# The prologue of a fused cross-attention and mixture-of-experts kernel is reordered

## The diff under test

The first 128 columns of the query weights are requested on the SP queue ahead of the context rows, where the ScalarE queue requested them, behind `vec_t`. The keys of the first pair, for both norms, go into one misc bank, and are written back by one unit of work. The final value of the latents is made on ScalarE and not on VectorE. VectorE takes the statistics of the second half of the context after its share of the first half is normalised; the normalising of the rows is dealt to ScalarE, VectorE and GpSimd (15 tiles, two of them tokens). The maxima are cut by chunks of 512 columns as the transposes leave them, in the order 1, 0, 2, 3, and the first four need only the context's `g`. The value weights are loaded, multiplied and copied in two groups of four pairs, and stand between `weigh` and the maxima; the high parts of the other query weights are made on ScalarE in two parts. The scores wait for the split of their own tiles only, and part of GpSimd's low parts (the query weights from pair 2, the last two groups of rows) moves into the body, to steps 2, 5 and 8. The idle matmuls that fill gaps of TensorE are placed anew (11 at the start, 2 before and 2 after the shift, none before `weigh`).

```diff
@@ -51,8 +51,10 @@
 COL_CHUNKS = -(-COLS // 512)
 HEAD = [slice(0, DH), slice(DH, P)]
 NT = PAIRS * KT
-MAXW = COLS // 4 // 2 * 2
-MAXR = -(-(SC - 3 * MAXW) // 2) * 2
+MAXR = -(-(COLS - 3 * 512) // 2) * 2
+FIRST_CHUNKS = (1, 0, 2, 3)
+WQ_PARTS = [slice(P, 2 * P), slice(2 * P, PAIRS * P)]
+LATE_ROWS = {5: 2, 8: 3}
 LAG = 6
...
-WARM_LATENTS, WARM_KEYS, WARM_ROWS, WARM_WEIGHED = 9, 2, 4, 2
+WARM_LATENTS, WARM_KEYS, WARM_ROWS, WARM_SHIFT = 11, 4, 2, 2
 CTX_HALVES = [(LATS, LATS + FULL // 2), (LATS + FULL // 2, KT)]
-ACT_ROWS = [range(LATS, LATS + 3), range(KT - 3, KT)]
-DVE_ROWS = [range(LATS + 3, LATS + FULL // 2), range(LATS + FULL // 2, KT - 3)]
-VALUE_PARTS = H // 4
-FIRST_PIECE = 4
+ACT_ROWS = [(2, 3), (10, 11), (12, 13)]
+DVE_ROWS = (4, 5, 6)
+POOL_ROWS = [(7,), (8, 9), (14,)]
+VALUE_STEPS = [("vw", 0, 0), ("vw", 0, 1), ("m1", 0), ("m1", 1), ("vw", 1, 0), ("vw", 1, 1), ("m1", 2), ("m1", 3),
+               ("m2", 0), ("m2", 1), ("m2", 2), ("m2", 3)]
+VALUE_AT = {step: n + 1 for n, step in enumerate(VALUE_STEPS)}
 KEY_PAIRS = [(0, 1), (1, 4), (4, PAIRS)]
 LATENT_SHIFT = {(0, 5 + step): (0, step) for step in range(4)} | {
     (p - 1 + late, k): (p, step) for p in range(1, PAIRS) for step, (late, k) in enumerate([(0, 11), (0, 12), (1, 1), (1, 6)])}
...
 FIRST_MAX = [("max", 0, j) for j in range(16)]
 BODY = [u for p in range(PAIRS) for _, us in sorted(slot_uses(p).items()) for u in us if u[0] != "m2"]
 EXPERTS = [("yt", 0), ("yt", 1), ("logits",), ("wt",), ("total",), ("back", 0), ("back", 1)]
...
@@ -369,9 +376,11 @@
         def twice(w):
             return w[:].rearrange("p (h o n) -> p h o n", h=2, o=2)
-        def value_bank(j):
-            return (o_ps[:, 1, :], score[:, SBANKS - 1, :], score[:, 0, :], score[:, 1, :])[j % VALUE_PARTS if j < 2 * VALUE_PARTS else 0]
+        def value_bank(step):
+            if step[0] == "vw":
+                return (o_ps[:, 1, :], score[:, SBANKS - 1, :])[step[2]] if step[1] == 0 else score[:, step[2], :]
+            return o_ps[:, 1 if step[0] == "m2" else (1, 0, 1, 0)[step[1]], :]
         block = ctx.enter_context(nc.Block())
...
@@ -380,18 +389,21 @@
             sp.dma_start(x_in[:, :, :], a["x"].rearrange("(p t) d -> p t d", t=QT)).then_inc(x_got, 16)
             half = FULL // 2
             rows = a["ctx"][0:FULL * P, :].rearrange("(p t) d -> p t d", t=FULL)
+            sp.dma_start(wq_raw[:, 0:P], a["wq_t"][:, 0:P]).then_inc(first_wq_in, 16)
             sp.dma_start(rows_in[:, LATS:LATS + half, :], rows[:, 0:half, :]).then_inc(rows_got, 16)
             sp.dma_start(rows_in[:, LATS + half:KT - 1, :], rows[:, half:FULL, :]).then_inc(rest_got, 16)
             sp.dma_start(rows_in[0:REST, KT - 1, :], a["ctx"][FULL * P:SC, :]).then_inc(rest_got, 16)
             sp.wait_ge(rest_got, 32)
-            sp.dma_start(wv[:, :, :], a["wv"]).then_inc(value_in, 16)
-            sp.dma_start(wo_t[:, :, :], a["wo_t"]).then_inc(value_in, 16)
+            for g in range(2):
+                pairs = slice(4 * g, 4 * g + 4)
+                sp.dma_start(wv[:, pairs, :], a["wv"][:, pairs, :]).then_inc(value_in[g], 16)
+                sp.dma_start(wo_t[:, pairs, :], a["wo_t"][:, pairs, :]).then_inc(value_in[g], 16)
             sp.dma_start(wk_t[:, P:], a["wk_t"][:, P:]).then_inc(wk_in, 16)
             sp.dma_start(wq_raw[:, P:], a["wq_t"][:, P:]).then_inc(wq_in, 16)
             sp.dma_start(router_t[:, :], a["router_t"]).then_inc(router_in, 16)
-            sp.wait_ge(value_copied, VALUE_PARTS)
-            sp.wait_ge(wq_split, 1)
+            sp.wait_ge(value_copied, VALUE_AT["vw", 1, 1])
+            sp.wait_ge(wq_split, 2)
             sp.dma_start(late_raw[:, :, :], a["units"][:, READY:UNITS, :]).then_inc(late_in, 16)
             sp.wait_ge(cols_split, COL_CHUNKS)
...
@@ -440,21 +447,32 @@
             chain(nc.gpsimd.tensor_tensor(lat_b[:], lat_w[:], b2, ALU.mult))
             nc.gpsimd.tensor_tensor(lat_b[:], lat_b[:], cond, ALU.add)
             chain(nc.gpsimd.tensor_tensor(lat_w[:], lat_w[:], w2, ALU.mult))
+            pool.wait_ge(var_done, 1)
+            nc.gpsimd.tensor_tensor(rstd[:, 0:LATS], token_var[:], minus_half[:, 0:LATS], ALU.pow).then_inc(rstd_done, 1)
             nc.gpsimd.tensor_scalar(q_affine[:, 0:1], lat_w[:], Q_SCALE, None, ALU.mult)
+            nc.gpsimd.tensor_scalar(q_affine[:, 1:2], lat_b[:], Q_SCALE, None, ALU.mult).then_inc(affine_done, 1)
             nc.gpsimd.tensor_tensor(less_bias[:], lat_b[:], bias1, ALU.subtract)
-            nc.gpsimd.tensor_scalar(q_affine[:, 1:2], lat_b[:], Q_SCALE, None, ALU.mult).then_inc(affine_done, 1)
             chain(nc.gpsimd.tensor_scalar(t2k[:], fold_base[:], lat_w[:], None, ALU.mult))
             nc.gpsimd.tensor_copy(t2k[:, 0:1], less_bias[:]).then_inc(t2k_done, 1)
-            for h, (lo, hi) in enumerate(CTX_HALVES):
+            pool.wait_ge(rows_ready, 1)
+            nc.gpsimd.tensor_copy(rows_in[:, 0:LATS, 1:D], normed2[:, :, 1:D]).then_inc(token_rows, 1)
+            def spread_of(h):
+                lo, hi = CTX_HALVES[h]
                 pool.wait_ge(var_done, 2 + h)
                 chain(nc.gpsimd.tensor_tensor(rstd[:, lo:hi], rstd[:, lo:hi], minus_half[:, lo:hi], ALU.pow))
                 nc.gpsimd.tensor_tensor(shrunk[:, lo:hi], shrunk[:, lo:hi], rstd[:, lo:hi], ALU.mult).then_inc(rstd_done, 1)
-                if h == 0:
-                    pool.wait_ge(rows_ready, 1)
-                    nc.gpsimd.tensor_copy(rows_in[:, 0:LATS, 1:D], normed2[:, :, 1:D]).then_inc(token_rows, 1)
+            def normalise(group):
+                for k in POOL_ROWS[group]:
+                    r = rows_of(k)
+                    ins = nc.gpsimd.tensor_scalar(rows_in[0:r, k, 1:D], rows_in[0:r, k, 1:D], mean[0:r, k:k + 1], rstd[0:r, k:k + 1],
+                                                  ALU.subtract, ALU.mult)
+                ins.then_inc(pool_rows, 1)
+            spread_of(0)
+            normalise(0)
             chain(nc.gpsimd.tensor_scalar(t2[:], fold_base[:], lat_w[:], None, ALU.mult))
...
+            normalise(2)
             for j in range(COL_CHUNKS):
                 pool.wait_ge(cols_copied, j + 1)
                 c = columns(j)
                 nc.gpsimd.tensor_tensor(cols_lo[:, c], cols_in[:, c], cols_hi[:, c].bitcast(F32), ALU.subtract).then_inc(cols_split, 1)
-            for g, (lo, hi) in enumerate(GROUPS):
+            def queries_weight_low(part):
+                pool.wait_ge(others_wq_high, part + 1)
+                w = WQ_PARTS[part]
+                nc.gpsimd.tensor_tensor(wq_lo[:, w], wq_raw[:, w], wq_hi[:, w].bitcast(F32), ALU.subtract).then_inc(wq_split, 1)
+            def rows_low(g):
+                lo, hi = GROUPS[g]
                 pool.wait_ge(high_set, g + 1)
                 if hi == KT:
                     hi = KT - 1
                     nc.gpsimd.tensor_tensor(rows_lo[0:REST, hi, :], rows_in[0:REST, hi, :], rows_hi[0:REST, hi, :].bitcast(F32), ALU.subtract)
                 nc.gpsimd.tensor_tensor(rows_lo[:, lo:hi, :], rows_in[:, lo:hi, :], rows_hi[:, lo:hi, :].bitcast(F32),
                                         ALU.subtract).then_inc(rows_split, 1)
-                if g == 0:
-                    pool.wait_ge(others_wq_high, 1)
-                    nc.gpsimd.tensor_tensor(wq_lo[:, P:], wq_raw[:, P:], wq_hi[:, P:].bitcast(F32), ALU.subtract).then_inc(wq_split, 1)
+            queries_weight_low(0)
+            rows_low(0)
+            rows_low(1)
             pool.wait_ge(cols_split, COL_CHUNKS)
...
@@ -494,6 +525,10 @@
             for n in range(NT):
                 if n in LATE_LOWS:
                     continue
+                if n == 2:
+                    queries_weight_low(1)
+                if n in LATE_ROWS:
+                    rows_low(LATE_ROWS[n])
                 pool.wait_ge(exps_done, n + 1 + SBANKS)
...
@@ -529,8 +564,6 @@
         @block.scalar
         def _(act):
             act.dma_start(vec_t[:, :], a["vec_t"]).then_inc(vec_in, 16)
-            act.dma_start(wq_raw[:, 0:P], a["wq_t"][:, 0:P]).then_inc(first_wq_in, 16)
             act.dma_start(wk_t[:, 0:P], a["wk_t"][:, 0:P]).then_inc(first_wk_in, 16)
             act.sem_inc(exps_done, SBANKS)
             for s in emptied + o_read:
...
             def keys_high(s, c):
                 lo, hi = KEY_PAIRS[c]
-                first = 1 - s
+                if c == 0:
+                    return take(("wk", 0, 0), lambda m: [
+                        (wk_all[HEAD[h], :, h, 0, :], m[HEAD[h], 0:2 * D].rearrange("p (s d) -> p s d", s=2)) for h in range(2)], wk_hi_done)
                 def outs(m):
-                    m = m[:, 0:(hi - lo) * D].rearrange("p (t d) -> p t d", d=D)[:, :, first:D]
-                    return [(wk[s][h][HEAD[h], lo:hi, first:D], m[HEAD[h]]) for h in range(2)]
+                    m = m[:, 0:(hi - lo) * D].rearrange("p (t d) -> p t d", d=D)
+                    return [(wk[s][h][HEAD[h], lo:hi, :], m[HEAD[h]]) for h in range(2)]
```

(288 more changed lines are left out.)

28 lines of the change are left out of this document (12 added, 16 removed).

## The program it belongs to

```python
x = x + xcond(ctx, layernorm(x), cond, cond, ln1_w, ln1_b, ln2_w, ln2_b, Wq, Wkv, Wo)
x = x + ffn(layernorm(x), router_w, gate_up_w, down_w, shared_gate_w, shared_up_w, shared_down_w)

def xcond(x, latents, shift, scale, ln1_w, ln1_b, ln2_w, ln2_b, Wq, Wkv, Wo):
    x = layer_norm(x, ln1_w, ln1_b)                      # 1601 context rows
    lat = layer_norm(latents, ln2_w, ln2_b) * (1.0 + scale) + shift   # 256 tokens
    q = lat @ Wq.T
    k, v = split(concatenate((x, lat)) @ Wkv.T)
    w = softmax(to_heads(q) @ to_heads(k).T / 8)
    return (w @ to_heads(v)) @ Wo.T
```

## The kernel as it stood

| | |
|---|---|
| median of 3 runs | 303.45 us (302.12 to 303.49) |
| the profiled execution | 303.64 us, longest core's span 301.9 us |
| spans of the eight cores | 297.3 to 301.9 us |
| granted TensorE clock, mean of each core | 0.966 to 0.986 |
| TensorE busy (matmul) | 285.6 us, 95% of the span |
| VectorE, ScalarE, GpSimd busy | 212.1, 199.5, 207.4 us |

### Profiler output for the unedited kernel

One profiled execution on the slowest core, in us unless ns is written; L12 is line 12 of the kernel. 1 busy time (PEld: TensorE's weight loads), 2 busy tenths in 40 slices (PEclk: granted clock), 3 DMA queues, 4 the chain that ended last, 5 costly groups with the idle time before them and its releaser, 6 DMA issues.

```text
span 301.9 us, 4451 instructions; the slowest of 8 cores (297.3 to 301.9 us)
## 1 busy us (share of the span) xinstructions
PE 285.6 (95%) x1450; PEld 231.6 (77%) x1450; DVE 212.1 (70%) x423; ACT 199.5 (66%) x410; POOL 207.4 (69%) x217
## 2 busy tenths in 40 slices
PE   6669899999999999999999999999999999997995
PEld 4556487677887887788788878887888788676993
DVE  2974614977775878587858577675868799468782
ACT  3474489558558846994598469657955786664452
POOL 5538577446756966588679778956986998645463
PEclk9695799999999999999999999999999999999799
DMA  6530530000000000000000000300000000000000
GB/s 126 167 115 2 208 131 0 2 0 0 2 0 0 1 2 1 0 2 0 0 1 2 1 2 0 130 2 0 1 2 0 1 0 2 1 0 0 2 1 21
DMA packets 2406, 7.02 MB, mean 23 GB/s; under 512 B 525, under 2 KB 1230, under 8 KB 2254
## 3 DMA queue, kind: packets, MB, share of 16 engines
q1 hardware_dynamic: 1950, 6.60, 7.0%
q10 hardware_dynamic: 432, 0.13, 0.3%
HBM read 6.60 MB, written 0.13 MB: 22 GB/s over the span
## 4 chain that ended last, share of the span: by engine, by line
PE 84%; DVE 7%; ACT 4%; DMA 2%; issue 1%; POOL 1%; POOLq 0%; SPq 0%; DVEq 0%; ACTq 0%
PE score L1029 10%; PE score L1031 10%; PE score L1030 10%; PE o_ps L1029 9%; PE o_ps L1031 9%; PE o_ps L1030 9%; PE misc L1104 7%; PE misc L1166 2%; PE misc L1167 2%; DMA early<-in_ctx 2%; PE o_ps L1049 2%; PE misc L1105 1%; PE misc L1090 1%; DVE part_max L785 1%; PE misc L1091 1%
## 5 line engine op out<-in xcount | busy, mean ns | idle before, releaser
L500 POOL TENSOR_TENSOR p_lo<-p,p_hi 128x512 fp32r<-128x512 f32 (+1 forms) x118 | 155.0, 1323 | 56.2 <-ACT p_hi L582 47.6
L581 ACT ACTIVATE p<-score 128x512 f32<-128x512 f32 (+1 forms) x120 | 72.7, 606 | 62.7 <-PE score L1031 62.2
L785 DVE TENSOR_REDUCE part_max<-misc 128x1 f32<-128x464 f32 (+1 forms) x128 | 75.7, 632 | 20.9 <-PE misc L1104 19.0
L582 ACT ACTIVATE p_hi<-score 128x512 fp32r<-128x512 f32 (+1 forms) x120 | 72.3, 603 | 0.0
L1029 PE MATMUL score<-g_hi,keys_split 128*128 128x512 f32 (+1 forms) x120 | 47.7, 397 | 1.0 <-DVE g_hi L796 1.0
L1029 PE MATMUL o_ps<-p_hi,keys_split 128*128 128x512 f32 (+1 forms) x120 | 48.6, 405 | 0.0
L1031 PE MATMUL o_ps<-p_lo,keys_split 128*128 128x512 f32 (+1 forms) x120 | 47.4, 395 | 0.0
L1031 PE MATMUL score<-g_lo,keys_split 128*128 128x512 f32 (+1 forms) x120 | 47.3, 394 | 0.0
L1030 PE MATMUL o_ps<-p_hi,keys_split 128*128 128x512 f32 (+1 forms) x120 | 47.2, 393 | 0.0
L1030 PE MATMUL score<-g_hi,keys_split 128*128 128x512 f32 (+1 forms) x120 | 47.2, 393 | 0.0
L1104 PE MATMUL misc<-keys_split,g_hi 128*128 128x464 f32 x96 | 35.0, 421 | 1.0 <-issue 0.7
(11 more groups left out here) (210 smaller groups left out, 516.7 us busy)
## 6 DMA issues: line engine op xcount, KB each, us to landing
early<-in_units SPq DMA_DIRECT2D x2, 960.0 KB, 4.8
early<-in_units SPq DMA_DIRECT2D x1, 1536.0 KB, 7.4
early<-in_ctx SPq DMA_DIRECT2D x2, 384.0 KB, 6.1
early<-in_wv SPq DMA_DIRECT2D x1, 512.0 KB, 4.8
early<-in_wo_t SPq DMA_DIRECT2D x1, 512.0 KB, 7.4
early<-in_wk_t SPq DMA_DIRECT2D x1, 448.0 KB, 8.1
early<-in_wq_t SPq DMA_DIRECT2D x1, 448.0 KB, 8.7
x_in<-in_x SPq DMA_DIRECT2D x1, 128.0 KB, 2.8
```

What stands on the lines that cost most here:

```text
L500: nc.gpsimd.tensor_tensor(p_lo[0:k, n % RP, :], p32[0:k, n % R32, :], p_hi[0:k, n % RP, :].bitcast(F32), ALU.subtract).then_inc(lows_done, 1)
L581: nc.scalar.activation(p32[0:k, n % R32, :], score[0:k, n % SBANKS, :], ACT.Exp)
L582: nc.scalar.activation(p_hi[0:k, n % RP, :], score[0:k, n % SBANKS, :], ACT.Exp).then_inc(exps_done, 1)
L785: nc.vector.tensor_reduce(part_max[:, b, c:c + 1], misc[:, i, 0:width], AX.X, ALU.max).then_inc(emptied[i], 1)
```

## Forecast, written ahead of the run

Bounds: VectorE's statistics chain to about 18 us, TensorE at low clock to 36 us, TensorE (95% busy) from the first score. Terms: 1.5 + 3.4 - 0.7 = 4.2 us gained, so 299.2 us, range 295.5 to 302.6.

## Timing with the edit

The kernel now needs 0.94% less time.

The changed kernel took 299.79 us (median; 298.75 to 300.65) against 303.0 us of the kernel before on the same chips. The ratio is 0.9906, with a 95% interval of 0.9884 to 0.9928, so it is faster by about 2.9 us, or 1%. One of the twelve executions of the kernel before ran in a slower state of the chip (333.19 us) and is left out of the ratio; without it that kernel's median is 302.75 us.

What follows compares the result with a forecast made beforehand.

Steps and rivals of the forecast that it cites:

- stage of the maxima: From 18 to 36 us, TensorE at a low clock: a closed hole and earlier full clock together win 3.4 us.
- The front of the prologue: Up to about 18 us, VectorE's chain: second-half statistics leave the path, keys' low parts shorten; 1.5 us won.
- an earlier return to full clock: TensorE between 18 and 36 us: fewer holes and waits bring full clock back sooner, winning about 2 us.
- The hole of 1.42 us: TensorE's gap behind ScalarE's copies, between 18 and 36 us: filled with value products, winning 1.42 us.
- The prediction's last piece of the maxima: Last of four column cuts of the maxima, 512, 512, 512 and 321: the same 1857 columns moved.
- Given back in the body: First steps of the body: low parts moved to GpSimd there cause waits, costing 0.7 us.
- The other side: Prologue and early body: low clock, held-back transposes and stalled first value products give 304.5 us; slower had chance 0.06.

## Review

### Why the prediction was right, and where its terms were off

The direction and the time were right: 299.2 us forecast, 299.79 us measured, 295.5 to 302.6 given. The sum was 4.2 us of gain, the result is 2.9 us by the times and 3.2 us by the mean spans. The main cause of the outcome is that the first score comes 7.0 us earlier and the rest of the kernel takes 3.8 us longer, because one addition on VectorE is held up by GpSimd. Neither size was foreseen: the gain of the stage of the maxima and the loss in the body were both forecast too small, and their errors (1.9 and 3.1 us) cancel in part. That the time came out within 0.6 us was in good part luck, and some of it is that the kernel before took 302.75 to 303.0 us in these executions, where the sum started from 303.4.

**The front of the prologue: forecast 1.5 us, measured 1.5 us.** The prediction said that on VectorE the statistics of the second half of the context leave the path to the first rows, and that the keys' low parts on it get shorter, less a few tenths for the context that is asked for later. It misread one thing: the keys' low parts had stood behind those rows and not ahead of them, and the change put them ahead, at 0.86 us. The context's statistics began 0.4 us later and the row transposes still 1.0 us earlier, and the first maximum began at 16.0 us in the mean of the cores and not at 17.5. The equality is partly chance. About 1.1 us of value products (four pairs of heads) now run ahead of the first maximum and had run behind it; with them counted on the same side, the front won about 2.6 us. And in this stretch the granted clock differs from core to core, whatever the kernel: from 12 to 16 us it was 0.50 to 0.68 in four cores before and 0.59 to 0.75 in four cores after. No run takes that apart.

**The stage of the maxima: forecast 3.4 us, measured 5.3 us.** The prediction read it as bound by TensorE at half clock, and expected one hole closed and an earlier return to full clock. The clock did not merely return earlier, it did not fall: from 24 to 28 us all eight cores were granted 0.50 to 0.55 of full speed (1.2 of 2.4 GHz at the lowest) before, after 1.42 us without matmuls that ended between 20.8 and 23.0 us and a shorter hole (0.7 to 1.2 us) ahead of the first maximum. After the change it was 1.00. The hole of 1.42 us, which the prediction saw closed, shrank to one of 0.84 us, again behind a copy by ScalarE. How much of the gain is the clock was measured on the kernel before, with ten idle matmuls put into these two holes and nothing else changed: the clock stayed at 1.00, the stage shrank from 17.6 to 14.9 us, and the kernel took 299.68 us where it had taken 302.95 (ratio 0.9889, 0.9857 to 0.9921). So 2.7 of the 5.3 us are the clock; which of the two holes lowered it was not tested. The other 2.6 us come with the new order. Of these about 1.1 us are the value products that went ahead of the first maximum, and 0.7 us are idle matmuls (1.55 us of them in the stage of the filled kernel, 0.87 us in the changed one); the rest is small savings in several groups, the value products among them. This is read from the two traces, and no run took it apart. TensorE's waits in the stage were 2.1 us before, 1.3 us in the filled kernel and 1.7 us in the changed one. (The prediction's last piece of the maxima is 322 columns wide and not 321, 1858 in all; nothing hangs on it.)

**Given back in the body: forecast 0.7 us, measured 3.8 us, and by another way.** The prediction expected waits of TensorE for late low parts from GpSimd. Those came to 0.18 us, at the third step. What cost the time is a collision of GpSimd with VectorE. The change starts the body 7 us earlier and moves about 3.7 us of low parts into its first steps, so GpSimd has a backlog and runs without a gap from 33.0 to 49.1 us (core 5). Into this falls one addition on VectorE of two rows of a single partition, both in SBUF. It took 3.29 us where it had taken 0.70 us, and ended 0.5 us after GpSimd's run did. Behind it stood the reductions that free TensorE's banks: TensorE was idle for 3.1 us in every core and, in six of the eight, ran at half clock for about 3 us afterwards (granted 0.57 from 50 to 54 us in core 5).

Two runs show that this is the cause of the loss. With that one step taken off VectorE (ScalarE made a copy in its place, the addition was left out) and GpSimd's work unchanged, TensorE's wait fell from 3.12 to 0.33 us and the kernel took 295.6 us (ratio 0.9758, 0.9731 to 0.9786). With the step left on VectorE and GpSimd's moved low parts replaced by zeros, the step took 0.71 us and the kernel 295.72 us (0.9763, 0.9731 to 0.9795). From the first score to the end the kernel took 262.7 us before, 266.5 us with the change, and 262.4 and 262.8 us in these two runs. The moved work itself therefore costs next to nothing there; its meeting with the two-input step costs about 4 us: 2.8 us of wait, and by subtraction about 1.2 us for the lowered clock.

The Trainium skill has a rule on such meetings, in "SBUF — State Buffer", section "Who interferes with whom": a VectorE instruction with two SBUF inputs contends with a GpSimd instruction that reads SBUF, while `tensor_reduce` does not, nor does an instruction with at most one SBUF input outside the modes that use two ports. The trace agrees: beside the same GpSimd run, the two-input addition took 3.29 us, and the subtraction that reads PSUM took its usual 1.29 us for two; the reductions ran beside that run in the kernel without the addition, and four of them took 2.29 us, against 2.27 us where GpSimd stood still.

The section "Summary: rules for kernel authors" of the same page says that the second of the two to issue is blocked until the first finishes. By that alone the addition, which began at 46.38 us, would have waited for one instruction, to 46.67 us; here it waited through three GpSimd instructions that followed each other without a gap, to 49.13 us. That is the exception even in this trace. The three two-input steps of the latents' shift met GpSimd with its next instruction directly behind in 72 cases in the eight cores: in 64 the step was let in after the one instruction that was running, and took 1.2 to 1.7 us; in the other 8, one per core, it was this addition. What made these 8 different no run here shows.

**The other side.** The prediction's way to a slower kernel, 304.5 us, named a clock that falls as before, transposes of the second half held back by the later statistics, and first value products of the body held up by GpSimd's added work. The clock did not fall in the stage of the maxima, TensorE did not wait for the second half's rows, and the last of the three came to 0.18 us. But the stall that did happen took more than half of what the prologue had won, and a sum of durations by engine could not show it, as it lies in which instructions of two engines overlap.

### What to carry to other kernels

When work is moved to GpSimd or an earlier start packs its work closer, look at what VectorE does in the same microseconds: one small VectorE instruction with two SBUF inputs waits for the GpSimd instruction that is running, and here once for three of them, and holds back everything queued behind it. Taking that step off VectorE gave about 4 us here, and so did taking away the GpSimd work that met it. An input in PSUM (the subtraction that has one kept its time) or a place where GpSimd has a gap (such steps took 0.67 to 0.70 us there) should serve as well; neither was tried with this step.

Before rearranging a stage whose matmuls run at half clock, fill the holes ahead of it with idle matmuls; here ten of them, about 2.6 us of matmuls where 2.2 to 2.6 us had been idle anyway, brought the first score 2.8 us forward and the time down by about 3.3 us, as much as the whole rearrangement left after its loss.
